# Near products ahead of the scores of a sub-step, and the own product of four heads behind the scores of the odd sub-steps

### Which function is being tuned?

```python
q = proj_chunk(Wq, bq); k = proj_chunk(Wk, bk); v = proj_chunk(Wv, bv)
out = _attn(q, k, v)
dil_idx = jnp.arange(0, SEG, DIL)          # DIL = 4, SEG = 128
kd = k[:, :, :, dil_idx, :]
vd = v[:, :, :, dil_idx, :]
w = 1.0 / (2 * NN)                          # NN = 2
for off in range(1, NN + 1):
    for sign in (-1, 1):
        n = seg_ids + sign * off
        valid = (n >= 0) & (n < S)
        nc = jnp.clip(n, 0, S - 1)
        cross = _attn(q, kd[:, nc], vd[:, nc])
        out = out + jnp.where(valid[None, :, None, None, None], cross * w, 0.0)
...
x = x + ga * attention(layernorm(x) * (1 + ca) + sa)
x = x + gb * experts(layernorm(x) * (1 + cb) + sb)
```

### What does the change do?

On TensorE the near products of sub-step t - 2 and the transposition of the own group go ahead of the two blocks of scores. The own group of four heads becomes a function of its own and goes behind the scores in the odd sub-steps. The transposition of the row maxima in sub-step 4 goes ahead of the v projection, and that of sub-step 9 goes to the end of the sub-step. On ScalarE the copy of the row maxima of sub-step 9 goes behind the exponentials. On VectorE the normalisation moves from the odd sub-step to the even one before it, still ahead of the maxima.

```diff
@@ -666,13 +666,17 @@
                     if n == 7:
                         mm = nc.tensor.matmul(bank[:, at + 4 * VW:at + NG * VW], pr[:, 0, :],
                                               v_own[:, u, i, k * HP + j, :], start=True, stop=True)
-                if t % 2 and n < 7:
-
-                    for h in range(4):
-                        half, k = divmod(h, CH)
-                        v = v_own[:, u, i, k * HP + j - 1 + half, 0:1]
-                        mm = nc.tensor.matmul(bank[h * HC:(h + 1) * HC, 512 - P:512], view(v, [(1, HC)]),
-                                              probs[:, (t - 1 + half) % PROBS, k, 0, :], start=True, stop=True)
+                if t % 2 == 0 or n == 7:
+                    mm.then_inc(av_done, 1)
+
+            def own_times_v(p, u, t):
+                i, j = divmod(t, HP)
+                bank = ps_o[t // 2 % 2]
+                for h in range(4):
+                    half, k = divmod(h, CH)
+                    v = v_own[:, u, i, k * HP + j - 1 + half, 0:1]
+                    mm = nc.tensor.matmul(bank[h * HC:(h + 1) * HC, 512 - P:512], view(v, [(1, HC)]),
+                                          probs[:, (t - 1 + half) % PROBS, k, 0, :], start=True, stop=True)
                 mm.then_inc(av_done, 1)
 
             def own_transposed(p, n):
@@ -690,10 +694,10 @@
                         experts_transposed(p - 2, t // 2)
                     if t == 1 and on(p + 3):
                         x_transposed(p + 3, (u + 3) % RING)
+                    if t == 4 and on(p):
+                        maxima_transposed(p, 1)
                     if t == 4 and on(p + 3):
                         project_v(p + 3)
-                    if t == 4 and on(p):
-                        maxima_transposed(p, 1)
                     if t == 5 and on(p - 1):
                         o_transposed(p - 1)
                     if t == 5 and on(p + 3):
@@ -706,12 +710,6 @@
                         g_transposed(p - 1)
                     if t >= 12 and on(p - 1):
                         experts_up(p - 1, (t - 12) // 2, t % 2)
-                    if on(p):
-                        scores_for_exp(p, u, t)
-                    if on(p + 1):
-                        scores_for_max(p + 1, (u + 1) % RING, t)
-                    if t == 9 and on(p + 1):
-                        maxima_transposed(p + 1, 0)
                     if t >= 2 and on(p):
                         probs_times_v(p, u, t - 2)
                     if t < 2 and on(p - 1):
@@ -720,6 +718,14 @@
                         own_transposed(p - 1, 6)
                     if t >= 4 and t % 2 == 0 and on(p):
                         own_transposed(p, (t - 4) // 2)
+                    if on(p):
+                        scores_for_exp(p, u, t)
+                    if on(p + 1):
+                        scores_for_max(p + 1, (u + 1) % RING, t)
+                    if t >= 3 and t % 2 and on(p):
+                        own_times_v(p, u, t - 2)
+                    if t == 9 and on(p + 1):
+                        maxima_transposed(p + 1, 0)
                     if t == 3 and on(p + 3):
                         project(p + 3, 0)
 
@@ -855,8 +861,6 @@
 
                     if t == 5 and on(p + 3):
                         qk_copy(p + 3, 1)
-                    if t == 9 and on(p + 1):
-                        max_evac(p + 1, 0)
                     if t == 10 and on(p - 1):
                         act.wait_ge(gT_done, p)
                         wait(act, uv_done, 4 * (p - 1))
@@ -868,7 +872,8 @@
                         nc.scalar.activation(ed[:, :], dlt[:, :], ACT.Exp).then_inc(ed_done, 1)
                     if on(p):
                         exps(p, t)
-
+                    if t == 9 and on(p + 1):
+                        max_evac(p + 1, 0)
                     if t == 3 and on(p + 3):
                         qk_copy(p + 3, 0)
 
@@ -1122,8 +1127,6 @@
                         max_parts(p, 1)
                     if t in (0, 2) and on(p - 2):
                         s_low(p - 2, t // 2)
-                    if t == 1 and on(p - 1):
-                        normalise(p - 1, 6)
                     if t == 3 and on(p + 4) and not (isinstance(p, int) and p == -4):
                         norm1_stats(p + 4, u)
                     if t == 5 and on(p - 1):
@@ -1155,8 +1158,10 @@
                         expert_weights(p - 1)
                     if t == 4 and on(p + 3):
                         v_copy(p + 3, (u + 3) % RING)
-                    if t >= 5 and t % 2 and on(p):
-                        normalise(p, (t - 5) // 2)
+                    if t >= 4 and t % 2 == 0 and on(p):
+                        normalise(p, (t - 4) // 2)
+                    if t == 0 and on(p - 1):
+                        normalise(p - 1, 6)
                     if on(p + 1):
                         maxima(p + 1, t)
                     if t == 1 and on(p - 1):
```

### Where does the old version spend its time?

How to read it: one execution, slowest core, us unless ns; L and a number is a source line. 1 busy time by engine, 2 the same in 40 slices (tenths; PEclk the granted TensorE clock), 3 DMA queues, 4 the chain that set the end, 5 groups by cost and what they waited for, 6 DMA issues and landing times.

```text
span 2541.2 us, 69357 instructions
## 1 busy us (share of the span) xinstructions
PE 2439.7 (96%) x25064; PEld 2177.7 (86%) x25064; DVE 2105.0 (83%) x5469; ACT 1657.8 (65%) x3575; POOL 1224.8 (48%) x1232
## 2 busy tenths in 40 slices
PE   3499999999999999999999999999999999999997
PEld 2388889889888988988988898898898889889886
DVE  3368888888888888888889888888888888888884
ACT  3356666667666667666766666666676666666652
POOL 3235455545545544554554554455455455445432
PEclk7679999999999999999999999999999999999998
DMA  4653564455455445445545545554654554464410
GB/s 109 84 90 66 91 98 74 84 100 79 81 97 87 79 90 98 76 83 101 79 81 96 91 77 88 99 76 81 101 85 77 95 92 78 86 100 77 72 40 24
DMA packets 226818, 213.69 MB, mean 84 GB/s; under 512 B 47392, under 2 KB 218024, under 8 KB 226480
## 3 DMA queue, kind: packets, MB, share of 16 engines
q1 hardware_dynamic: 226480, 209.26, 49.0%
HBM read 80.90 MB, written 22.37 MB: 41 GB/s over the span
## 4 chain that ended last, share of the span: by engine, by line
PE 93%; DVE 1%; DMA 1%; SPq 1%; POOL 1%; issue 1%; ACT 1%; POOLq 0%; DVEq 0%; ACTq 0%
PE ps_o L663 18%; PE ps_d L456 14%; PE ps_d L457 12%; PE ps_d L458 12%; PE ps_o L674 6%; PE ps_s L643 5%; PE ps_m L628 5%; PE ps_s L645 4%; PE ps_m L630 4%; PE ps_d L530 3%; PE ps_d L588 2%; PE ps_o L681 2%; PE ps_o L667 2%; PE ps_d L580 2%; PE ps_d L496 1%; PE ps_d L559 1%
## 5 line engine op out<-in xcount | busy, mean ns | idle before, releaser
L1003 DVE TENSOR_REDUCE mx<-ps_m 128x16 f32<-128x512 f32 x1024 | 698.8, 683 | 74.6 <-PE ps_m L630 68.9
L792 ACT ACTIVATE probs<-ps_s 128x512 f32<-128x512 f32 x1024 | 593.3, 593 | 154.9 <-PE ps_s L645 151.8
L663 PE MATMUL ps_o<-v_blk,probs 128*128 128x68 f32 x4096 | 659.4, 279 | 1.7 <-DVE o_grp L1021 0.9
L663 PEld LDWEIGHTS ps_o<-v_blk,probs 128*128 128x128 f32 x4096 | 553.9, 193 | 2.4 <-issue 1.1
L628 PE MATMUL ps_m<-KS,QS 96*128 96x128 bf16 x2048 | 345.3, 222 | 28.4 <-ACT KD L774 26.7
L643 PE MATMUL ps_s<-QS,KS 106*128 106x128 bf16 x2048 | 349.0, 224 | 7.3 <-DMA QS<-mT 7.3
L1232 POOL TENSOR_TENSOR s_act<-s_act,wexp 128x512 f32<-128x512 f32 x128 | 133.7, 1044 | 437.6 <-DVE wexp L1086 276.9
L630 PE MATMUL ps_m<-KD,QS 96*128 96x128 bf16 x2048 | 340.9, 220 | 0.0
L645 PE MATMUL ps_s<-QS,KD 106*128 106x128 bf16 x2048 | 340.7, 220 | 0.0
L643 PEld LDWEIGHTS ps_s<-QS,KS 106*128 106x128 bf16 x2048 | 190.4, 99 | 99.9 <-issue 81.4
L1021 DVE TENSOR_TENSOR o_grp<-ps_o,rsum 128x320 f32<-128x320 f32 x512 | 251.7, 492 | 17.6
(11 more groups left out here) (137 smaller groups left out, 6550.2 us busy)
## 6 DMA issues: line engine op xcount, KB each, us to landing
QS<-parts SPq DMA_DIRECT2D x384, 128.0 KB, 4.7
KS<-parts SPq DMA_DIRECT2D x384, 128.0 KB, 6.4
gates<-g_scr SPq DMA_DIRECT2D x64, 384.0 KB, 3.7
v_dil<-v_scr SPq DMA_DIRECT2D x256, 68.0 KB
x_in<-in_L_attn_x_dram SPq DMA_DIRECT2D x64, 256.0 KB, 4.1
x_res<-in_L_attn_x_dram SPq DMA_DIRECT2D x64, 256.0 KB, 2.6
out_dram<-x_res SPq DMA_DIRECT2D x64, 256.0 KB, 4.6
QS<-mT SPq DMA_DIRECT2D x256, 20.0 KB
```

The source lines that it names most:

```text
L663: mm = nc.tensor.matmul(bank[:, at:at + 4 * VW], pr[:, 1, :], v_blk[:, i, k * HP + j, :, :].rearrange("p g w -> p (g w)"), start=True, sto ...
L792: nc.scalar.activation(probs[:, t % PROBS, :, :, :].rearrange("p k n q -> p (k n q)"), ps_s[t % 2][:, :], ACT.Exp).then_inc(exp_done, 1)
L1003: nc.vector.tensor_reduce(mx[:, i, j, :, :].rearrange("p k s -> p (k s)"), ps_m[t % 2][:, :].rearrange("p (s n) -> p s n", n=ND), AX_X, AL ...
```

### What were the times without the change?

| what | value |
|---|---|
| median of 3 runs | 2547.55 us (2546.01 to 2549.2) |
| the profiled execution, its own time | 2543.03 us |
| its span in the profile | 2541.2 us |
| TensorE (PE) matmul busy | 2439.7 us, 96% of the span |
| VectorE (DVE) busy | 2105.0 us, 83% |
| ScalarE (ACT) busy | 1657.8 us, 65% |
| GpSimd (POOL) busy | 1224.8 us, 48% |
| share of TensorE in the chain of work that ended last | 93% |
| mean of one softmax exponential on ScalarE (L792, x1024) | 593 ns |
| mean of one copy of q or k out of its bank (L811, x256) | 471 ns |
| median of one copy of the own group (L798, x448) | 278 ns |

### What was predicted before the run?

TensorE, busy for 96% of the span, was taken to set the time. Waits of 1.95 us for about 62 pairs (121 us), less 20 us for matmul order, plus some 5 us for VectorE, gave 2650 us, between 2605 and 2680.

### Faster or slower?

Slower: a run takes 5.5% more time than it did.

The changed kernel took 2687.65 us (median of 4 runs, 2681.95 to 2689.06) against 2547.02 us before (median of 4 runs): 1.0547 of the time, with a 95% interval of 1.0528 to 1.0565, or 140.6 us more. The profiled execution took 2681.95 us with a span of 2680.2 us. The forecast of slower came true, but the time lies above the range of 2605 to 2680 us.

A forecast was written before the change was run, and what follows sets the result against it.

The forecast's parts named there:

- sub-step 4, wait for the copy of q: Row maxima transposed right behind the q projection need shared bank ps_d[0] copied out; TensorE stands about 1.1 us.
- sub-step 9, wait for the copy of the maxima: Transposition for the experts waits for ScalarE to copy the maxima out of ps_d[0]; about 0.6 us stand open.
- wait for the copy of the own group: Sub-step 6: transposition comes 0.45 us behind the own product, while ScalarE still has an exponential and the copy; 0.25 us.
- VectorE's earlier normalisation: VectorE, 83% busy, normalises earlier and holds the maxima up a little in sub-steps 0 to 2; could add some 5 us.
- order of the kinds of matmul: Up to 0.1 us saved in 7 places of a pair, own products with scores between; at most 45 us, 20 counted.
- strongest way to the other side: Copies come early enough that both bank waits shrink below 0.3 us; 0.7 us a pair saved, ending near 2530 us.

The follow-up runs named there:

- Half undone: Changed kernel with sub-step 9's row maxima transposed ahead of the own product again and ScalarE copying them out ahead of the exponentials: 2657.42 us, ratio 1.0436.

### Why was the prediction right in direction and too low in time?

**The main cause.** TensorE sets this kernel's time and had almost no waits. The change puts the transposition of the row maxima in sub-step 4 straight behind the q projection, whose bank it reuses and ScalarE must first copy out. The stretch grew from 1.53 to 2.71 us in each pair of segments, and with the v projection put back in between the kernel took 2608.9 instead of 2687.7 us: 79 us of the 141. The second cause is the same bank in sub-step 9: the maxima's transposition at the end of the sub-step leaves its copy uncovered, 0.87 us instead of 0.11 us. Half undone, it gave 30 us, and both edits together 110 us (2578.1 us). So the forecast had the right two causes for most of the time.

The forecast was 2650 us, 103 us over the kernel before; 140.6 us came, and the time lies 8 us above the range. Its sum was 68 + 37 + 16 us of waits, less 20 us for cheaper changes between kinds of matmul, plus 5 us for VectorE. What was missing is 20 us in the two waits on the bank, whose size was wrong, and 12 us in VectorE's step, whose mechanism was wrong. This is what each term came to, by pair (times about 62 pairs):

| term | forecast us a pair | measured us a pair | how it was measured |
|---|---|---|---|
| sub-step 4, wait for the copy of q | 1.1 | 1.26 | put back alone: 39.58 to 38.32 |
| sub-step 9, wait for the copy of the maxima | 0.6 | 0.76 | 0.87 less 0.11 in the trace; 0.49 of it by the partial undoing |
| wait for the copy of the own group | 0.25, in sub-step 6 | 0.25, in sub-step 8 | near block 0.64 to 0.39 |
| VectorE's earlier normalisation | 0.08 | 0.27 | put back, without the seventh group: 37.83 to 37.56 |
| order of the kinds of matmul | -0.32 | -0.28 | what is left: 0.55 less by near products first (in which a wait of 0.11 in sub-step 2 is counted), 0.27 more by the own group's transposition ahead of the scores |
| sum | 1.71 | 2.26 | |

**Both waits on the bank were taken too small, by 0.16 us each.** The forecast counted to the end of ScalarE's copy. TensorE started 0.14 us after that end in both places (copy to 1200.95, matmul at 1201.09; copy to 1216.91, matmul at 1217.05; in 50 of 61 and in all 62 waits of the trace). That handover was in no row that the forecast used, because before the change nothing waited there. Twice 0.14 us makes 17 us. A further 0.06 us of sub-step 4 went into the v projection, 1.50 instead of 1.44 us long behind the maxima's transposition.

**The step whose mechanism failed is the one on VectorE**, that it "normalises earlier now and holds the maxima up a little in sub-steps 0 to 2, which could add some 5 us". The maxima cost nothing: TensorE waited for them 1.5 us in the whole run, and 1.6 us before. In sub-step 2 it was the near products, now ahead of the scores, that waited for VectorE, 0.11 us a pair, until the normalisation of the seventh group had freed their bank. What the earlier normalisation did was to let GpSimd start the sum of the groups earlier, beside VectorE's low part of the experts' input. That operation took 1385 ns instead of 932 ns (medians), and TensorE, which waits for it ahead of the experts' first products, started them 0.25 us later in each pair. With the normalisation behind it the same operation took 693 ns and the distance was 0.91 instead of 1.17 us; measured on the kernel with both transpositions put back, this took the median from 2578.1 to 2570.7 us, and 17 us by the length of a pair in the trace. All of the normalisation put back on the changed kernel, the seventh group too, gave 2707.9 us, 20 us more, as the near products of sub-step 2 then waited longer for that group. An engine off the path had set when another engine's work started, and what that collided with was not asked.

**The wait for the own group was right in size by luck, and wrong in place.** The forecast put 0.25 us in sub-step 6, but there ScalarE's copy came in time. In sub-step 8 it didn't: near products take 0.39 us there without the wait, 1.04 us in every fourth pair with it and about 0.50 us in the others, because there ScalarE is behind by the copies of v and of the near keys, 1.71 and 1.78 us long. The busy share of ScalarE (65% before) says nothing of such a backlog; the timeline of the sub-step does.

**The gain of the new order was argued from the wrong place,** and that it came out near the 20 us of the forecast is luck. The forecast hoped for part of 0.1 us at each of the seven own products, by having scores ahead of them. Nothing of that came: an own product starts 0.09 us late behind the scores as it does behind near products. The gain lies at the near products: four of them take 0.39 us behind fp32 work and 0.45 us behind the bf16 scores. Against it, the transposition of the own group ahead of the scores costs some 0.04 to 0.08 us in each of six sub-steps, 0.27 us a pair on balance, besides its wait. Near products first with the transposition left behind the scores is the one form that paid: that kernel, which also had its row maxima transposed and its groups normalised nearly as before, took 2525.6 us against 2548.2 us for the kernel before, ratio 0.992 (0.990 to 0.994); 0.28 us a pair, 17 us, of that gain are seen in the steady part. Why fp32 matmuls are quicker behind fp32 work is not shown by any run.

The forecast's strongest way to the other side, both waits on the bank below 0.3 us, did not come true: they were 1.2 and 0.8 us.

### What carries over to other kernels?

Where a full engine reuses a buffer that another engine must first empty, the work between the two uses is what hides the copy: before moving either, count the copy, the handover (0.14 us here, where a bank had to come free) and the other engine's backlog at that very sub-step against the work that remains. When an engine off the path is made to finish earlier, write down who starts because of it and which operation that then runs beside. A reordering that bundles several moves is worth taking apart: of this one, near products first saved about 0.55 us a pair, and the moves that came with it cost 2.8 us.

### What did the runs show of the hardware?

An fp32 subtraction of VectorE with both inputs in SBUF (128x512) took 693 ns alone and 1385 ns beside GpSimd's fp32 addition. The operations of VectorE with one input in PSUM weren't touched: the low part of the experts' activations took 681 ns beside GpSimd's work and 684 ns without. In the trace after the change GpSimd's addition runs from 1219.11 to 1220.38 and VectorE's from 1219.55 to 1220.94. If VectorE stood still to 1220.38 and then needed its 693 ns, it would end at 1221.07, 0.13 us later than it did. The sum is 0.13 to 0.14 us too long in the same way wherever an addition of GpSimd was under way when VectorE's operation began: with 0.40 us of it left the operation took 0.95 us (before the change), with 0.28 us left 0.83 us (in the kernel of 2525.6 us). In the trace after the change the next operation of GpSimd took 1.07 us instead of 0.73 us. The Trainium skill, in its page "SBUF — State Buffer", section "Who interferes with whom", says that a VectorE instruction with two SBUF inputs contends with a GpSimd instruction that reads SBUF, that the pair of ports they share is an exclusive lock, and that the order of issue decides who is blocked. The trace agrees with that rule, to within the 0.13 us.

A block of near products (fp32, 68 columns, four matmuls) costs 0.39 us behind fp32 work and 0.45 us behind bf16 work, at the full granted clock in both cases. From the end of a copy on ScalarE to the start of the matmul that waited for it 0.14 us pass where the matmul needs the bank that the copy emptied, but only 0.05 us where it needs what the copy wrote (the own group: copy to 1173.27, matmul at 1173.32). Behind VectorE it is 0.15 us for a freed bank (1195.96 to 1196.11) and 0.05 to 0.06 us for the written input of the experts (1220.94 to 1220.99). Why the two differ is not shown.
